# Where GpSimd takes a square root: ahead of a mixture-of-experts loop, or inside its seventh tile

**Trace summary.** How to read it: one execution, slowest core, us unless ns; L and a number is a source line. 1 busy time by engine, 2 the same in 40 slices (tenths; PEclk the granted TensorE clock), 3 DMA queues, 4 the chain that set the end, 5 groups by cost and what they waited for, 6 DMA issues and landing times.

```text
span 403.5 us, 6472 instructions
## 1 busy us (share of the span) xinstructions
PE 290.2 (72%) x2116; PEld 223.0 (55%) x2117; DVE 239.9 (59%) x746; ACT 150.8 (37%) x343; POOL 159.1 (39%) x183
## 2 busy tenths in 40 slices
PE   3969489997641969999954899763599853584533
PEld 3544346787541969999942477652277542462213
DVE  3573767996684244455356999866133216558876
ACT  2425218887121222332321578812155420410361
POOL 2349321334304147776413243340547732423102
PEclk9997959998855898999975999955599995655565
DMA  7980000000114564876430000000111301000001
GB/s 254 429 359 3 0 0 2 2 2 2 52 52 125 181 219 109 254 248 206 143 123 3 0 2 2 3 26 28 35 30 48 54 34 52 0 2 1 0 0 52
DMA packets 17989, 31.64 MB, mean 78 GB/s; under 512 B 2403, under 2 KB 9573, under 8 KB 17317
## 3 DMA queue, kind: packets, MB, share of 16 engines
q1 hardware_dynamic: 15524, 26.24, 18.5%
q0 software_dynamic: 2432, 4.99, 5.0%
HBM read 26.63 MB, written 4.59 MB: 77 GB/s over the span
## 4 chain that ended last, share of the span: by engine, by line
PE 41%; DVE 29%; issue 10%; DMA 7%; POOL 7%; ACT 5%; SPq 0%; DVEq 0%; POOLq 0%; ACTq 0%
PE bank L494 34%; DVE arena L1254 6%; DVE mx L1360 5%; DMA arena<-token_rows,row_from 3%; PE bank L512 3%; POOL result_rows L442 2%; DVE stats L1265 2%; POOL arena L427 2%; DMA x<-x_in 2%; ACT yT L1003 1%; DVE y L1274 1%; DVE hmx L1728 1%; DMA arena<-result_rows 1%; DVE x L1381 1%; DMA result_rows<-arena,row_to 1%
## 5 line engine op out<-in xcount | busy, mean ns | idle before, releaser
L1254 DVE TENSOR_TENSOR arena<-arena,bank 128x512 f32<-128x512 f32 (+1 forms) x38 | 23.6, 620 | 57.6 <-PE bank L494 56.5
L427 POOL DMA_INDIRECT arena<-token_rows,row_from x38 | 37.8, 996 | 38.8 <-DVE row_from L1494 27.8
L406 POOL TENSOR_TENSOR arena<-arena 128x512 f16<-128x512 f32 (+1 forms) x32 | 28.6, 917 | 60.1 <-ACT arena L1101 60.1
L442 POOL DMA_INDIRECT result_rows<-arena,row_to x38 | 37.7, 993 | 27.6 <-DVE arena L1522 20.1
L512 PE MATMUL bank<-pack_a_sb,y 128*128 128x128 f32 x64 | 17.0, 410 | 37.6 <-DVE y L1274 35.5
L494 PE MATMUL bank<-kblk,arena 128*128 128x385 f32 (+3 forms) x112 | 41.1, 507 | 1.9 <-ACT arena L1070 0.9
L494 PE MATMUL bank<-d_sb,arena 128*128 (+1 forms) x274 | 38.2, 281 | 1.9 <-DVE arena L1522 1.9
L1152 ACT ACTIVATE arena<-bank 128x512 f32<-128x512 f32 (+1 forms) x38 | 20.7, 545 | 50.0 <-PE bank L494 50.0
L494 PEld LDWEIGHTS bank<-d_sb,arena 128*128 128x128 f32 (+1 forms) x274 | 34.4, 195 | 2.8 <-issue 2.7
L1003 ACT ACTIVATE yT<-bank 128x512 f32<-128x512 f32 x16 | 9.6, 598 | 69.6 <-PE bank L512 69.6
L512 PEld LDWEIGHTS bank<-pack_a_sb,y 128*128 128x128 f32 x64 | 11.0, 180 | 43.4 <-issue 36.4
(11 more groups left out here) (270 smaller groups left out, 615.6 us busy)
## 6 DMA issues: line engine op xcount, KB each, us to landing
g_ring<-gate SPq DMA_DIRECT2D x23, 256.0 KB, 3.1
u_ring<-up SPq DMA_DIRECT2D x23, 256.0 KB, 3.6
d_sb<-down SPq DMA_DIRECT2D x1, 2048.0 KB, 14.9
d_sb<-down SPq DMA_DIRECT2D x1, 1536.0 KB, 23.2
token_rows<-y SPq DMA_DIRECT2D x6, 256.0 KB, 2.2
g_sb<-gate SPq DMA_DIRECT2D x1, 1408.0 KB, 17.3
u_sb<-up SPq DMA_DIRECT2D x1, 1408.0 KB, 20.2
pack_d_sb<-pack_d SPq DMA_DIRECT2D x1, 1175.0 KB, 10.5
```

The costliest lines, as they stand in the source:

```text
L406: pool.tensor_tensor(prT[:, t % 2, 1, c0 * P:c1 * P], prF[:, c0 * P:c1 * P], prT[:, t % 2, 0, c0 * P:c1 * P], ALU.subtract)\
L427: pool.indirect_dma_start(xsl[:, s % XR, :], None, token_rows[k], row_of(row_from, s))\
L442: pool.indirect_dma_start(result_rows[k], row_of(row_to, s), ysl[:, s % YR, :], None)\
L1254: return dve.tensor_tensor(o, a, b, op)
```

**Timings so far.**

| what | before |
|---|---|
| time, median of 3 (us) | 404.13 (403.56 to 406.11) |
| the profiled execution, its own time (us) | 405.34 |
| its span in the profile (us) | 403.5 |
| PE busy | 290.2 us, 72% of the span |
| DVE busy | 239.9 us, 59% |
| POOL busy | 159.1 us, 39% |
| ACT busy | 150.8 us, 37% |
| chain that ended last, by engine | PE 41%, DVE 29%, issue 10%, DMA 7%, POOL 7%, ACT 5% |
| gathers of both mixtures (L427) | 38, mean 996 ns of POOL |
| scatters of both mixtures (L442) | 38, mean 993 ns of POOL |

**Reference program.**

```python
def _L1_ffn_ref(x, router_w, router_b, gate_w, up_w, down_w):
    logits = jnp.einsum('bth,eh->bte', x, router_w) + router_b
    topv, topi = jax.lax.top_k(logits, TOP_K)          # 2 of 8
    gates = jax.nn.softmax(topv, axis=-1)
    ...
        w = jnp.sum(gates * (topi == e), axis=-1)
        h = jax.nn.silu(jnp.einsum('bth,fh->btf', x, gw)) * jnp.einsum('bth,fh->btf', x, uw)
        y = jnp.einsum('btf,hf->bth', h, dw)
        return (acc + y * w[..., None], None)

# in _L3_xattn_ref, the last attention
def _layernorm(x, g, b):
    m = jnp.mean(x, axis=-1, keepdims=True)
    var = jnp.var(x, axis=-1, keepdims=True)
    return (x - m) * jax.lax.rsqrt(var + EPS_LN) * g + b
kh = _split_heads(_layernorm(k @ wk, ln_gamma, ln_beta))
vh = _split_heads(_layernorm(v @ wv, ln_gamma, ln_beta))
```

**Modification.** POOL's wait for the variances and the two operations of the square root move from between the first six gathers and the loop into the loop's seventh turn, in front of its scatter. Nothing else changes.

```diff
@@ -433,11 +433,11 @@
                 pool.wait_ge(sem("row_from"), k + 1)
                 for s in range(XR):
                     fetch(s)
-                if k == 0:
-                    pool.wait_ge(sem("c3_var"), 1)
-                    rstds(rs3[:, :], mv3[:, :, 1], eps6, "c3_rstd")
                 pool.wait_ge(sem("row_to"), k + 1)
                 for s in range(n):
+                    if k == 0 and s == 6:
+                        pool.wait_ge(sem("c3_var"), 1)
+                        rstds(rs3[:, :], mv3[:, :, 1], eps6, "c3_rstd")
                     pool.wait_ge(sem("ysl"), TILES1 * k + s + 1)
                     pool.indirect_dma_start(result_rows[k], row_of(row_to, s), ysl[:, s % YR, :], None)\
                         .then_inc(sem(f"res{s % YR}"), 16)
```

**Forecast.** TensorE was taken to bound the first mixture's loop. The pause (3.73 us) and the half-clock tile (1.81 us) sum to 5.54 us, all expected to reach the end, giving 398.6 us, range 397.2 to 401.0.

**Effect.** The edit saved 1.0% of the run time.

The changed kernel took 401.05 us (median of 7 runs, 398.93 to 401.88) beside 405.4 us for the kernel before on the same chip (7 runs, 403.56 to 406.71). The ratio is 0.9896, 95% interval 0.9869 to 0.9924: a gain of 4.2 us, between 3.1 and 5.3 (the two medians themselves lie 4.35 us apart).

What follows compares the result with a forecast made beforehand.

Steps and rivals of the forecast that it cites:

- The mechanism: First mixture, seventh tile: TensorE idles 3.56 us because POOL issues its gather only after waiting 12.16 us for VectorE's variances.
- The two terms: First mixture: 3.73 us of pause removed at the seventh tile and 1.81 us of half-clock slowness after it, together 5.54 us.
- the second term: First mixture, tile after the pause: 4.60 us at half clock, 1.81 more than 2.79, expected to vanish without the pause.
- The moved work: Square root's two operations, about 1.3 us of POOL time, enter the loop's seventh turn; claimed to stay hidden from TensorE.
- The step that failed: From the first mixture's loop to the kernel's end: all 5.54 us saved lie on the path that sets the end.
- The level: Whole kernel: forecast total time of 398.6 us, range 397.2 to 401.0.
- The strongest way to the other side: First mixture's early tiles: scatters delay weights, two pauses with half-clock tiles give about 409 us; chance 0.02 slower by over 1%.

**Why the prediction was wrong.**

**The mechanism was right.** It said that TensorE stood idle for 3.56 us at the seventh tile of the first mixture because POOL had waited for the variances of the last attention, with the first results unscattered and the seventh gather behind them. In the changed kernel the gather goes out at 140.35 us in place of 147.99 and the pause is gone. That the wait is the cause, and not the place of the two operations, is shown by the kernel that left them in front of the loop and only took the variances two turns of DVE earlier: the pause went too, and it gained 5.4 us (4.3 to 6.6). With the variances a turn later than before, the pause grew to 5.24 us and the kernel was 3.7 us slower. With eight gathers issued ahead of the square root in place of six, which still stood and waited in front of the loop, the seventh tile came on time too, and the kernel gained 4.3 us (2.7 to 5.8).

**The two terms were right.** 3.73 us for the pause and 1.81 for the tile at half clock behind it make 5.54; from the first transpose to the landing of the last scatter the loop took 5.53 us less in the first pair of traces (77.63 and 72.10) and 6.01 less in the second executions (78.03 and 72.02), where the kernel before also lost 0.35 us at a late weight tile. That the second term hangs on a long pause is shown by the kernel with the variances one turn earlier: a pause of 1.20 us left the clock at full speed, and the tile after it took 2.98 us, not 4.60.

**The moved work is hidden.** The two operations of the square root, predicted as 1.3 us of POOL time, were busy for 1.25 us and put the next scatter off by about 1.5, and PE kept its 2.79 us per tile through it.

**The step that failed** is that all of the 5.54 us would reach the end. The median of the runs fell by 4.35 us (ratio 0.9896, 0.9869 to 0.9924, so 3.1 to 5.3 us). The run times alone would not settle it: 5.54 lies just outside that interval, but inside that of the same change measured a second time (a gain of 4.7 us, 2.9 to 6.5), and the kernel with the variances two turns earlier, whose loop took the same 72.2 us, gained 5.4. But in both pairs of traces the span fell by only 4.6 to 4.7 us, and they show where the rest went: the stretch behind the loop took 197.3 us in place of 196.2, and 196.9 in place of 196.0 in a second pair. Its largest piece is eight multiplications of the last attention that ran at the full clock before (1.25 us) and at the half clock after (2.29 us), in both executions of each kernel; by the start of the same work on the second batch that cost 0.69 us in the first pair and 1.02 in the second. In the first pair a gather of the second mixture also landed 0.4 us later (4.23 against 3.82 us). The loss is not a price of the missing pause: over eight traces of six kernels this stretch lay between 195.9 and 197.5 us, and its shortest and its longest belong to a kernel with hardly a pause and to the one with the longest pause. So a term of about 1 us either way (an estimate from that spread) for where the clock changes in the stages behind was missing from the sum. Why the clock had not risen there in the changed kernel is open: no run isolated it, and with two traces of each kernel it may in part be chance.

The Trainium skill, in "TensorE: Matmul & The Clock Gate", section "What's actually happening", says that the rise of the clock is "run-variable", falling at different multiplications depending on the phase at the kernel's start. The traces agree: in two executions of the kernel before, the gate multiplications of the second tile of the second mixture took 1.46 us in one (from 290.55, with a granted clock of 0.59 in the microsecond from 291.00) and 1.00 us in the other (from 289.11, 0.78 in the microsecond from 289.00), so the rise came later in the work in the first. At the eight multiplications of the last attention, the two executions of each kernel were alike.

**The level was off as well.** The forecast of 398.6 us took 5.54 from 404.13, a median of three runs; with four more runs the kernel before stood at 405.4, within a spread of 3.2 us (403.56 to 406.71). Three of its runs could not fix a median to better than a microsecond. Of the 2.45 us between 398.6 and 401.05, 1.27 is that base and 1.2 the smaller gain. Either one alone would have left the time inside the range of 397.2 to 401.0, which the two together passed by 0.05 us; with both allowed for, the range should have reached to about 402 (an estimate: 405.4 - 5.54 + 1, and a microsecond of spread).

**The strongest way to the other side**, weights that come late for the early tiles and so new pauses, did not happen: the tiles follow each other every 2.79 us. Late weight tiles held TensorE up in two of the eight traces, each time 6.0 us from issue to landing and at a cost of about 0.4 us, far behind the early tiles: with the variances one turn earlier than before, and in the second execution of the unchanged kernel. So it is no sign of what early scatters do.

The main cause of the measured outcome: POOL no longer blocks in front of the loop for the variances, so the tokens of the seventh tile are there and TensorE loses neither 3.73 us of time nor 1.81 us at half clock (the loop took 72.10 us in place of 77.63); about 1 us of it was lost again behind the loop in both pairs of traces.

**What to carry to other kernels.**

An engine that issues transfers in program order should never wait for something that comes late while transfers of its own are due: either put the wait where its event is long past, or make the event earlier, which here was worth as much (5.4 us against 4.2 to 4.7, intervals overlapping). Count how many transfers are issued ahead of such a wait: with six gathers ahead the stall showed at the seventh tile, on another engine, and with eight ahead no tile after the first waited for its tokens. And when a stall of TensorE of some microseconds is removed (3.56 and 5.24 us brought the half clock here, 1.20 us did not), add the slow tile behind it to the gain, take the gain for the loop and not yet for the kernel, and allow about a microsecond either way for where the clock changes in the stages behind (195.9 to 197.5 us here for the same work). A base taken from three runs was off by as much again (404.13 against 405.4).

**What the hardware showed.**

After a pause of 3.56 us the clock fell only as TensorE resumed. The windows of the kernel before (stretch, length, busy us and count of PE, PEld, DVE, ACT and POOL, granted clock, DMA share, GB/s):

```profile
151.00:151.50 0.50, 0.00 (x0) 0.00 (x0) 0.00 (x0) 0.00 (x0) 0.50 (x1) 1.00 0.78 271
151.50:152.00 0.50, 0.38 (x2) 0.33 (x3) 0.00 (x0) 0.02 (x1) 0.20 (x2) 0.87 0.09 29
152.00:152.50 0.50, 0.50 (x3) 0.50 (x4) 0.00 (x0) 0.26 (x1) 0.50 (x1) 0.50 0.21 66
```

TensorE had been idle since 148.06 and started again at 151.62; the granted clock was 1.00 up to 151.5 and 0.50 from 152.0, and it was back at 1.00 by 155.5. In the kernel with the variances one turn later, TensorE was idle from 147.43 to 152.67, and there the clock fell within the pause:

```profile
147.00:152.00 5.00, 0.43 (x4) 0.23 (x3) 1.41 (x5) 0.17 (x1) 3.87 (x5) 0.94 0.54 179
152.00:154.00 2.00, 1.33 (x6) 1.32 (x7) 0.00 (x0) 0.28 (x1) 1.39 (x3) 0.50 0.10 37
```

It was below 1.00 before 152.0 and at 0.50 from there on, though the first transpose came at 152.67. So a pause of 3.56 us cost a slow tile, a pause of 5.24 us a slower one (5.47 us in place of 4.60), and a pause of 1.20 us none.
